# VectorE's order inside a slot, roots finished by GpSimd, and two loads swapped, in a Mamba-2 and mixture-of-experts layer

## What was changed

It does four things. Part of the norms of a slot (statistics and the root's guess) moves from behind the scan's second half to the first half, ahead of that half's convs; their application moves into the second half, right behind its product with CBT; the convs of part 3 then follow the scan's last update directly. The output norms' statistics stay at the slot's end, and their application moves to the next slot, behind its first product with CBT. GpSimd does the root's factor and Newton steps, 13 instructions for one root, between VectorE's guess and its application, and the stores of y and of the feed-forward input are issued in the next slot. On SyncE the load of the decay rows of the next group goes ahead of the load of x.

```diff
@@ -355,6 +356,14 @@
                     e.wait_ge(s.act_wo, f - 1)
                 e.dma_start(out=[m.v, m.tmp][f % 2], in_=T["W_outT"][f * 128:(f + 1) * 128, :]
                             ).then_inc(s.wo_ld[f % 2], 16)
+        if cc == 3 and 0 <= g + 1 < NGRP:
+            e.wait_ge(s.e1_st, 16 * (g + 2))
+            if g >= 0:
+                e.wait_ge(s.pe_e, 32 * (g + 1))
+            for i in range(4):
+                e.dma_start(out=m.rhsE[64 + 2 * i:66 + 2 * i, :].rearrange("s (h i) -> s h i", h=NH),
+                            in_=T["e1_d"][(g + 1) * 64:(g + 2) * 64, i * CH:(i + 1) * CH].rearrange(
+                                "(s h) i -> s h i", s=2)).then_inc(s.rhs_ld, 16)
         if -1 <= c < NT - 1:
             n = c + 1
             if n % 4 == 0:
@@ -366,14 +375,6 @@
                 e.wait_ge(s.pe_mp, 2 * n)
             e.dma_start(out=m.x_tok, in_=T["xs_d"][n // 4 * DIN:(n // 4 + 1) * DIN, n % 4 * CH:(n % 4 + 1) * CH],
                         transpose=True).then_inc(s.x_ld, 16)
-        if cc == 3 and 0 <= g + 1 < NGRP:
-            e.wait_ge(s.e1_st, 16 * (g + 2))
-            if g >= 0:
-                e.wait_ge(s.pe_e, 32 * (g + 1))
-            for i in range(4):
-                e.dma_start(out=m.rhsE[64 + 2 * i:66 + 2 * i, :].rearrange("s (h i) -> s h i", h=NH),
-                            in_=T["e1_d"][(g + 1) * 64:(g + 2) * 64, i * CH:(i + 1) * CH].rearrange(
-                                "(s h) i -> s h i", s=2)).then_inc(s.rhs_ld, 16)
         if c + 10 < NT and c > FIRST:
             u_load(c + 10)
         if cc == 3 and 0 <= g + 1 < NGRP:
@@ -421,13 +422,35 @@
     w_dr = T["W_inT"].rearrange("(dc q) f -> q dc f", q=128)
     e.dma_start(out=w_sb[:, :, DIN:DPROJ], in_=w_dr[:, :, DIN:DPROJ]).then_inc(s.ld_win, 16)
     e.dma_start(out=w_sb[:, :, 0:DIN], in_=w_dr[:, :, 0:DIN]).then_inc(s.ld_win_z, 16)
-    for c in range(FIRST, LAST + 1):
+    c_ = Steps(e, s.pool_step)
+    for c in range(FIRST, LAST + 2):
         g, cc = c // 4, c % 4
+        if out_cols(c - 1):
+            e.wait_ge(s.dve_ovar, c)
+            rsqrt_newton(e, c_, m, *out_cols(c - 1)).then_inc(s.pool_orstd, 1)
+        if 0 <= c - 1 < NT:
+            e.wait_ge(s.dve_yn, c)
+            e.dma_start(out=T["yb_d"][(c - 1) * CH:c * CH, :], in_=m.y).then_inc(s.yn_st, 16)
+        if 0 <= c - 3 < NT:
+            t = c - 3
+            e.wait_ge(s.dve_h, t + 1)
+            e.dma_start(out=T["hb_d"][t * CH:(t + 1) * CH, :], in_=m.nh).then_inc(s.hb_st, 16)
+        if c > LAST:
+            break
+        if -3 <= c < NT:
+            ffn_cast(e, T, s, c + 3)
+            if c == NT - 1:
+                ffn_cast(e, T, s, 35)
         if c == FIRST:
             for t in lnu_tiles(c):
+                e.wait_ge(s.dve_var, t + 1)
+                rsqrt_newton(e, c_, m, 1, 1).then_inc(s.pool_rstd, 1)
                 e.wait_ge(s.dve_lnu, t + 1)
                 e.dma_start(out=T["lnu_d"][t * CH:(t + 1) * CH, :], in_=m.nh).then_inc(s.lnu_st, 16)
         for part in range(4):
+            if part == 1 and c in NORMS:
+                e.wait_ge(s.dve_var, NORMS[c] + 1)
+                rsqrt_newton(e, c_, m, *norm_cols(*norm_tiles(c))).then_inc(s.pool_rstd, 1)
             for i in range(len(PLAN[c][part])):
                 for x in silus_after(c, part, i):
                     p, gx = x % 18, x // 18
@@ -438,29 +461,17 @@
                         f = gx * 16 + p - 2
                         e.dma_start(out=T["xs_d"][f * 128:(f + 1) * 128, :], in_=m.xsil[p % 2]
                                     ).then_inc(s.xs_st[p % 2], 16)
-            if part == 2:
-                if c > FIRST:
-                    for t in lnu_tiles(c):
-                        e.wait_ge(s.dve_lnu, t + 1)
-                        e.dma_start(out=T["lnu_d"][t * CH:(t + 1) * CH, :], in_=m.nh).then_inc(s.lnu_st, 16)
-                if 0 <= c - 2 < NT:
-                    t = c - 2
+            if part == 1 and c in NORMS:
+                tu, t = norm_tiles(c)
+                if tu is not None:
+                    e.wait_ge(s.dve_lnu, tu + 1)
+                    e.dma_start(out=T["lnu_d"][tu * CH:(tu + 1) * CH, :], in_=m.nh).then_inc(s.lnu_st, 16)
+                if t is not None:
                     e.wait_ge(s.dve_x1, t + 1)
                     e.dma_start(out=T["x1_d"][t * CH:(t + 1) * CH, :], in_=m.v).then_inc(s.x1_st, 16)
         if cc == 0 and 0 <= g + 1 < NGRP:
             e.wait_ge(s.dve_cs, g + 2)
             e.dma_start(out=T["e1_d"][(g + 1) * 64:(g + 2) * 64, :], in_=m.csh).then_inc(s.e1_st, 16)
-        if 0 <= c < NT:
-            e.wait_ge(s.dve_yn, c + 1)
-            e.dma_start(out=T["yb_d"][c * CH:(c + 1) * CH, :], in_=m.y).then_inc(s.yn_st, 16)
-        if 0 <= c - 2 < NT:
-            t = c - 2
-            e.wait_ge(s.dve_h, t + 1)
-            e.dma_start(out=T["hb_d"][t * CH:(t + 1) * CH, :], in_=m.nh).then_inc(s.hb_st, 16)
-        if -3 <= c < NT:
-            ffn_cast(e, T, s, c + 3)
-            if c == NT - 1:
-                ffn_cast(e, T, s, 35)
     e.wait_ge(s.x1_st, 16 * NT)
     e.wait_ge(s.hb_st, 16 * NT)
     e.wait_ge(s.ffn_cast, 16 * 36)
@@ -712,20 +723,28 @@
     e.activation(out=m.es, in_=m.y, func=AF.Square, accum_out=m.st[:, 5:6]).then_inc(s.act_sq, 1)
 
 
-def rsqrt(e, c, m, a, b):
-
-    cols = lambda ap: ap[:, a:b + 1:2] if b > a else ap[:, a:a + 1]
-    v, y, t = cols(m.st), cols(m.rs), cols(m.rt)
-    c.done(e.tensor_scalar(cols(m.rs.bitcast(U32)), cols(m.st.bitcast(U32)), -0.5, 1597463007.0, OP.mult, OP.add))
-    c.done(e.tensor_scalar(v, v, 0.5, None, OP.mult))
+def cols(ap, a, b):
+    return ap[:, a:b + 1:2] if b > a else ap[:, a:a + 1]
+
+
+def rsqrt_guess(e, m, a, b):
+
+    return e.tensor_scalar(cols(m.rs.bitcast(U32), a, b), cols(m.st.bitcast(U32), a, b), -0.5, 1597463007.0,
+                           OP.mult, OP.add)
+
+
+def rsqrt_newton(e, c, m, a, b):
+
+    v, y, t, w = cols(m.st, a, b), cols(m.rs, a, b), cols(m.rt, a, b), cols(m.rv, a, b)
+    c.done(e.tensor_scalar(w, v, -0.5, None, OP.mult))
     for i in range(3):
         c.done(e.tensor_tensor(t, y, y, OP.mult))
-        c.done(e.tensor_tensor(t, t, v, OP.mult))
+        c.done(e.tensor_tensor(t, t, w, OP.mult))
+        c.done(e.tensor_scalar(t, t, 1.5, None, OP.add))
+        last = e.tensor_tensor(y, y, t, OP.mult)
         if i < 2:
-            c.done(e.scalar_tensor_tensor(y, t, 1.5, y, OP.subtract, OP.mult))
-        else:
-            c.done(e.tensor_scalar(t, t, -1.0, 1.5, OP.mult, OP.add))
-            c.done(e.tensor_tensor(y, y, t, OP.mult))
+            c.done(last)
+    return last
 
 
 def vector_stats(e, c, m, src, col):
@@ -734,10 +753,18 @@
     c.done(e.bn_aggr(m.st[:, col:col + 2], m.bs))
 
 
-def vector_norms(e, m, s, c_, tu, tv):
-
-    if tu is None and tv is None:
-        return
+def norm_tiles(c):
+
+    tu = lnu_tiles(c)
+    return tu[0] if tu and c > FIRST else None, c - 2 if 0 <= c - 2 < NT else None
+
+
+def norm_cols(tu, tv):
+    return 1 if tu is not None else 3, 3 if tv is not None else 1
+
+
+def vector_norm_stats(e, m, s, c_, tu, tv):
+
     if tu is not None:
         b, k = u_home(tu)
         e.wait_ge(s.u_ld[b], 16 * (k + 1))
@@ -747,13 +774,19 @@
         e.wait_ge(s.act_unit, UNIT["o", 2 * tv + 1] + 1)
         vector_stats(e, c_, m, m.v, 2)
         c_.done(e.tensor_scalar(m.st[:, 3:4], m.st[:, 3:4], EPS_LN, None, OP.add))
-    rsqrt(e, c_, m, 1 if tu is not None else 3, 3 if tv is not None else 1)
+    rsqrt_guess(e, m, *norm_cols(tu, tv)).then_inc(s.dve_var, 1)
+
+
+def vector_norm_apply(e, m, s, c_, tu, tv, n):
+
+    e.wait_ge(s.pool_rstd, n + 1)
     if tu is not None:
         if tu > 0:
             e.wait_ge(s.lnu_st, 16 * tu)
         if tv is not None and tv > 0:
             e.wait_ge(s.hb_st, 16 * tv)
-        e.tensor_scalar(m.nh, m.u[b], m.st[:, 0:1], m.rs[:, 1:2], OP.subtract, OP.mult).then_inc(s.dve_lnu, 1)
+        e.tensor_scalar(m.nh, m.u[u_home(tu)[0]], m.st[:, 0:1], m.rs[:, 1:2], OP.subtract, OP.mult
+                        ).then_inc(s.dve_lnu, 1)
     if tv is not None:
         e.wait_ge(s.u_ld[1], 16 * (3 + tv + 1))
         e.scalar_tensor_tensor(m.c1[:, tv:tv + 1], m.st[:, 2:3], -1.0, m.rs[:, 3:4], OP.mult, OP.mult)
@@ -763,18 +796,34 @@
         c_.done(e.tensor_scalar(m.st[:, 7:8], m.st[:, 7:8], EPS_LN, None, OP.add))
 
 
-def vector_outputs(e, m, s, c_, c):
-
-    y, t = 0 <= c < NT, c - 2
-    o = 0 <= t < NT
-    if y:
+NORMS = {}
+for _c in range(FIRST, LAST + 1):
+    if norm_tiles(_c) != (None, None):
+        NORMS[_c] = len(lnu_tiles(FIRST)) + len(NORMS)
+
+
+def out_cols(c):
+
+    y, o = 0 <= c < NT, 0 <= c - 2 < NT
+    return (5 if y else 7, 7 if o else 5) if y or o else None
+
+
+def vector_out_stats(e, m, s, c_, c):
+    if 0 <= c < NT:
         e.wait_ge(s.act_sq, c + 1)
         c_.done(e.tensor_scalar(m.st[:, 5:6], m.st[:, 5:6], 1.0 / DIN, EPS_RMS, OP.mult, OP.add))
-    if y or o:
```

(33 more changed lines are left out.)

## The program it belongs to

```python
def mixer(u):                                   # u: layer norm of x
    zxbcdt = u @ W_in.T + b_in                  # z 2048, xBC 2304, dt 32
    xBC = silu(conv_b + sum(xp[:, k:k+l] * conv_w[:, k] for k in range(4)))   # causal, depthwise
    x, B, C = xBC[:2048], xBC[2048:2176], xBC[2176:]     # 32 heads of 64, state 128
    dt = softplus(dt_raw + dt_bias); A = -exp(A_log)
    # chunked scan: inside a chunk, and from the states before it
    Y = einsum('bcin,bcjn,bcijh,bcjh,bcjhp->bcihp', C, B, exp(segments of cumsum(dt*A)), dt, x)
    Y += einsum('bcln,bchpn,bclh->bclhp', C, prev_states, exp(cumsum(dt*A))) + D * x
    y = Y * silu(z)
    y = y * rsqrt(mean(y*y) + eps) * norm_w
    return y @ W_out.T + b_out
# ffn: 8 experts of 512, the best 4 per token, and a shared expert of 2048, all silu(gate)*up, then down
```

## Where the time went without the edit

| | |
|---|---|
| time, median of 3 runs | 4431.74 us (4311.6 to 4500.82) |
| the profiled execution | 4275.11 us |
| span of its slowest core (1) | 4273.6 us; cores 4149.6 to 4273.6 |
| busy: TensorE, VectorE, ScalarE, GpSimd | 63%, 47%, 26%, 13% |
| mean granted clock of TensorE, core 1 | 0.812 |
| from 300 to 1900 us (mixer): TensorE, VectorE, ScalarE, GpSimd busy | 957.96, 1059.39, 684.85, 136.59 us |

### Profiler output for the unedited kernel

One profiled execution on the slowest core, in us unless ns is written; L12 is line 12 of the kernel. 1 busy time (PEld: TensorE's weight loads), 2 busy tenths in 40 slices (PEclk: granted clock), 3 DMA queues, 4 the chain that ended last, 5 costly groups with the idle time before them and its releaser, 6 DMA issues. The chain is left out here.

```text
span 4273.6 us, 46415 instructions; the slowest of 8 cores (4149.6 to 4273.6 us)
## 1 busy us (share of the span) xinstructions
PE 2685.2 (63%) x14450; PEld 1347.8 (32%) x14450; DVE 2014.6 (47%) x3848; ACT 1131.7 (26%) x1573; POOL 569.3 (13%) x716
## 2 busy tenths in 40 slices
PE   0436555655665665666632249888888899655577
PEld 0112222222222222222211014666666674222233
DVE  2546576676667666566634001222222124456654
ACT  0434444444444444344410001111111121000000
POOL 0000000010000000000001730111111111112210
PEclk9767777777877877777865669999999999877888
DMA  8444544444443444344558731676776653344421
GB/s 155 89 102 86 120 112 91 112 121 109 101 118 103 102 113 104 89 98 107 127 135 233 268 116 60 136 150 130 152 149 141 143 107 98 100 129 138 126 82 58
DMA packets 600432, 513.79 MB, mean 120 GB/s; under 512 B 420240, under 2 KB 509504, under 8 KB 595648
## 3 DMA queue, kind: packets, MB, share of 16 engines
q1 hardware_dynamic: 510560, 277.83, 28.7%
q0 software_dynamic: 89632, 232.99, 20.1%
HBM read 435.80 MB, written 235.41 MB: 157 GB/s over the span
## 5 line engine op out<-in xcount | busy, mean ns | idle before, releaser
L536 PE MATMUL PB<-rhsE,lhsE 72*128 72x512 bf16 x256 | 130.3, 509 | 678.0 <-ACT es L690 525.3
L1056 PE MATMUL PB<-hT,su 128*128 128x512 bf16 x1024 | 257.7, 397 | 279.6 <-issue 151.0
L490 PE MATMUL PA<-lnuT,W_in_sb 128*128 128x512 bf16 x1152 | 296.3, 406 | 111.2 <-ACT cv L630 111.1
L1111 PE MATMUL PA<-hT,egu 128*128 128x256 bf16 x2272 | 275.5, 282 | 116.1 <-DMA egu<-gu_bd,widx 64.0
L1314 DVE TENSOR_TENSOR act_s<-scr,PB 128x512 bf16<-128x512 bf16 x142 | 97.7, 688 | 523.3 <-PE PB L1122 523.3
L1213 DVE TENSOR_TENSOR act_s<-scr,PB 128x512 bf16<-128x512 bf16 x128 | 87.4, 687 | 514.8 <-PE PB L1056 320.0
L1201 ACT ACTIVATE scr<-PA 128x512 bf16<-128x512 f32 x128 | 76.3, 597 | 865.6 <-PE PA L1050 471.8
L1050 PE MATMUL PA<-hT,sg 128*128 128x512 bf16 x1024 | 250.5, 389 | 78.3 <-ACT scr L1201 42.6
L505 PE MATMUL PA<-W_out_sb,ynT 128*128 128x512 bf16 x1024 | 277.4, 432 | 33.3 <-DMA ynT<-yb_d 33.3
L499 PE MATMUL PA<-W_in_sb,lnuT 128*128 128x512 bf16 x1024 | 292.8, 437 | 0.0
L1111 PEld LDWEIGHTS PA<-hT,egu 128*128 128x128 bf16 x2272 | 228.9, 101 | 168.2 <-issue 122.3
(11 more groups left out here) (211 smaller groups left out, 4537.8 us busy)
## 6 DMA issues: line engine op xcount, KB each, us to landing
ys_s<-yst SPq DMA_DIRECT2D x142, 256.0 KB
xs_s<-zz SPq DMA_DIRECT2D x25, 1024.0 KB, 10.4
u_res<-u SPq DMA_DIRECT2D x35, 512.0 KB, 5.9
xs_d<-xsil POOLq DMA_DIRECT2D x128, 128.0 KB, 2.1
yb_d<-y POOLq DMA_DIRECT2D x32, 512.0 KB, 3.0
x_d<-v POOLq DMA_DIRECT2D x32, 512.0 KB, 6.9
egu<-x_d SPq DMA_DIRECT2D x32, 512.0 KB
out<-edn SPq DMA_DIRECT2D x32, 512.0 KB, 3.5
```

Of the source, the lines that this page charges most:

```text
L490: mm = e.matmul(ps, m.W_in[:, k * DPROJ + DIN + f * 128:k * DPROJ + DIN + (f + 1) * 128], m.lnuT[g % 2][:, k * GT:(k + 1) * GT], start=(k ...
L536: e.matmul(m.B2[q % 2], m.lhsE[g % 2][:, cc * CH:(cc + 1) * CH], m.rhsE[:, ho * 2 + q * 512:ho * 2 + (q + 1) * 512], start=True, stop=False)
L1056: mm = e.matmul(m.B2[ic % 2], m.su[:, k * ISH + ic * 128:k * ISH + (ic + 1) * 128], hT[:, k * GT:(k + 1) * GT], start=(k == 0), stop=(k == 7))
L1111: mm = e.matmul(m.A2[h][:, i * BS:(i + 1) * BS], gu[:, k * IEXP + (2 * h + i) * 128:k * IEXP + (2 * h + i + 1) * 128], xT[:, k * BS:(k + 1 ...
```

## Forecast, written ahead of the run

A loop through VectorE, ScalarE and TensorE was taken to bound the mixer, with no engine full. About 165 us from the norms and 70 us from the loads' swap, together 235 us off 4431.74, gave 4200 us, range 4040 to 4320.

## Timing with the edit

The kernel now needs 6.6% less time.

| | before | changed |
|---|---|---|
| median of 10 runs | 4386.85 us (4311.6 to 4630.35) | 4123.24 us (4018.41 to 4336.59) |
| ratio, 95% interval | | 0.934 (0.9288 to 0.9392) |
| first to last product with CBT, core 1 | 1889.2 us | 1637.4 us |
| the same, median of the 8 cores | 1879.5 us | 1636.2 us |
| an average slot by c % 4 (0, 1, 2, 3), core 1 | 67.7, 57.9, 62.3, 52.6 us | 57.9, 49.9, 51.7, 48.7 us |

The changed kernel is faster.

A forecast was written before the change was run, and what follows sets the result against it.

The forecast's parts named there:

- the loop through VectorE, ScalarE and TensorE: Mixer: no engine is full, this loop bounds it; ScalarE's waits for the last convs take 145.6 us in 800 us.
- Ten microseconds off the second half, three back in the first, net seven in 24 slots, 165 us: Mixer slots with many conv units: statistics and most root work leave the pace-setting stretch, less 3 us; about 165 us gained.
- the 4.3 us that stayed in the second half: Second half of a slot: applying the norms stays there, but ahead of the state updates; 4.3 us of work.
- The fourth slot of a group: Mixer: the 7 us net gain was counted only in the 24 slots with many conv units.
- GpSimd's roots, counted as 3.1 us saved twice in every slot: Each slot's two roots: about 3.1 us of the root's 3.4 us go from VectorE to GpSimd, each time.
- The fear that GpSimd would need 10 us and more for a root: Thirteen dependent GpSimd steps take 10 us and more; VectorE waits at both halves' openings and stores queue; slower had 0.06.
- its figure of 4530 us: Whole time if slow GpSimd steps lose 5 us per slot beyond the gain; slower had 0.06.
- Postponing the output norms, counted as a cost of 3 us a slot: Next slot's opening: applying the output norms there, and the skip product waiting for y's later store, cost 3 us.
- The loads' swap, counted as 9 us in each of 8 groups, 70 us, on its own: Group's end: TensorE's 16.2 us wait for decay rows goes; 9 us counted for each of 8 groups, 70 us.
- The reasoning about ScalarE's square: Group's end: ScalarE is busy with its square until just before 1241, so only 9 us of the 16.2 us counted.
- The sum: Whole kernel: about 235 us off 4431.74, that is 4200 us; the feed-forward part doesn't change.

## Afterwards

### Why the prediction was right, and where its terms were off

**The main cause.** The gain comes from VectorE's order, not from less work on VectorE. In a slot's second half VectorE had 11.6 us of norms between the scan's last update and the last convs, while ScalarE and TensorE waited for these convs; in the first half it had idle time. With whole roots on VectorE, no postponed output norms and the loads swapped, moving statistics and root into the first half took the mixer from 1878.0 to 1671.6 us (206 us), and applying the norms ahead of the updates took another 85 us, to 1586.7 us. Put back into the second half, with nothing else altered, statistics and root cost 203 us. VectorE was busy some 1230 us in the mixer in all of these kernels. The kernel with all parts of the change took 1636.2 us, 243 us less than the 1879.5 before. The kernels of 1671.6 and 1586.7 us also have GpSimd's new order of issue (two stores and a weight cast); no run has that alone, so its share of the 206 us is not shown. The 203 us are free of it, and the 85 us too, but for the stores of what is applied, which are issued one part of the slot earlier.

**That the loop through VectorE, ScalarE and TensorE sets the pace: right.** ScalarE's wait for the convs fell from 145.6 to 40.9 us in 800 us, while the busy time of TensorE (1155 and 1170 us) and ScalarE (810 and 808 us) in the mixer hardly moved.

**Ten microseconds off the second half, three back in the first, net seven in 24 slots, 165 us: right in kind, somewhat small.** Without the swap of the loads the mixer became 207 us shorter (1879.5 to 1672.8 us). On core 1, with the swap, the second halves of the three slots with many conv units became 12.7, 12.0 and 15.0 us shorter and the first halves 2.9, 4.0 and 4.6 us longer, net 8.0 to 10.6 us a slot. The term that was mis-sized is the norms' application: the 4.3 us that stayed in the second half were given no value for standing ahead of the updates. There they fill VectorE's wait for TensorE's product (53.1 us in 800 before, 18.5 us with the application ahead), and that place was worth 85 us. The fourth slot of a group was given nothing either, yet moving statistics and root made its second half 6.9 us shorter as well.

**GpSimd's roots, counted as 3.1 us saved twice in every slot: wrong in sign.** With the roots put back on VectorE and the rest of the change kept, the mixer was 22 us shorter, 1613.8 against 1636.2 us, and no core of the one reached a core of the other (1604.2 to 1621.8 against 1626.1 to 1647.9 us). The ratio to before was 0.9302 (0.9211 to 0.9393), which by itself can't be told from 0.934. A root took GpSimd 5.4 us from its first to its last step (median of 77 on core 3, 4.4 to 7.0), where the whole root took VectorE 3.1 us, and VectorE stood waiting for it 2.6 us a slot behind the next product. The first root falls, on VectorE, into time that was idle anyway. With the roots on GpSimd the second halves were up to 2.0 us shorter, less than the 3.1 us that were counted, and the first halves 1.0 to 3.3 us longer (core 1). The fear that GpSimd would need 10 us and more for a root did not come true; its figure of 4530 us doesn't follow from its own terms either, as 5 us in 32 slots on 4431.74 give about 4590, unless the swap's 70 us come off.

**Postponing the output norms, counted as a cost of 3 us a slot: right in sign.** Applied at the slot's end again, with the roots on VectorE, they gave another 27 us (1613.8 to 1586.7 us), not quite 1 us a slot. The first halves became 1.2 to 1.4 us shorter by it on core 1. So the 3 to 5 us by which the change made them longer were only in part this cost; 1.0 to 3.3 us of them came with GpSimd's roots. In 800 us the wait for y's store went from 22.6 to 8.8 us, and ScalarE's wait for the norm that reads `v` from 35.6 to 3.1 us.

**The loads' swap, counted as 9 us in each of 8 groups, 70 us, on its own: wrong as a term.** The swap alone gave 1.0022 (0.9929 to 1.0115): TensorE's 16 us wait overlapped with VectorE's norms, which ran until the next slot's first product, 1.4 us past the last exponential, and the wait changed its name. Taken out of the changed kernel it cost 37 us. There the slot at a group's end was 8.6 us longer, the 9 us that were counted, but the slot behind it 3.3 us shorter, for a reason that no run shows. So the swap pays, but only behind the new order, and half of what was counted. The reasoning about ScalarE's square was sound; it missed that VectorE was as late.

**The sum.** 235 us were forecast, and the mixer, the part that the prediction was about, lost 243 us. That these are so near is luck: without the swap the change gave 207 us where 165 were counted, and the swap 37 us where 70 were, and the two misses nearly cancel. Seen by parts, VectorE's order was worth 291 us with the loads swapped, the postponed norms cost 27 of these and GpSimd's roots 22. The ratio of the whole time, 0.934 (0.9288 to 0.9392), stands for about 290 us of the median of 4386.85, of which some 45 us are not in the mixer and stay open. The forecast hit its range, but it would have named the wrong parts to keep: the kernel without the postponed norms and without GpSimd's roots has the shortest mixer, and its profiled execution took 3953.21 us.

### What to carry to other kernels

Where several engines pass work round in a loop, look for the stretch in which the others wait for one engine and for the stretch in which it waits for them, and move what nobody is waiting for from the first into the second; 7 us a slot moved so were worth 203 us here, with the same busy time. What has to stay can still stand where that engine itself waits (85 us here). A wait that ends together with another one on a parallel path can be worth nothing until the other is gone (the loads' swap: 0 us, then 37 us). Handing small dependent steps to a second engine costs the handover and its slower steps, and gains nothing where the first engine has idle time at that place (here it lost 22 us).

### What the runs showed of the hardware

GpSimd's small steps were disturbed by VectorE. In the changed kernel, core 3, 894 of its 1001 root instructions took under 0.26 us, but 100 took over 0.4 us, up to 1.26 us, some 59 us in all beyond the usual 0.2. Every one of the 100 ended within 0.13 us of the end of a VectorE instruction (of the others 19 in 901 did): 31 with the product with CBT and 57 with conv steps, which read two operands from SBUF, 8 with other steps of two operands, and 4 with a copy. Timeline of GpSimd and VectorE, core 3:

```profile
1121.93 0.20 POOL L744 TENSOR_TENSOR rs<-rs,rt 128x2 f32<-128x2 f32 x1
...
1123.31 1.23 DVE L916 TENSOR_TENSOR es<-es,CBT 128x2048 bf16<-128x2048 bf16 x1 [4.36 <-ACT es L701]
1123.32 1.26 POOL L744 TENSOR_TENSOR rs<-rs,rt 128x2 f32<-128x2 f32 x1
```

The same instruction on 128x2 elements takes 0.20 us, and 1.26 us where it starts 0.01 us after a VectorE product of 1.23 us. The Trainium skill, SBUF — State Buffer, section "Who interferes with whom", says that a VectorE instruction with two SBUF inputs contends with a GpSimd instruction that reads SBUF, and calls the lock on the ports that the two engines share exclusive. The trace agrees: the GpSimd step here ended 0.04 us after the product, and 96 of the 100 slow steps with a VectorE step of two operands. This is a part of why a root took 5.4 us there, 59 us over 77 roots or 0.8 us a root. The larger part is the spacing of the steps: undisturbed, most of them start 0.34 to 0.37 us apart on GpSimd, and 0.27 us apart in VectorE's root.
